# Attention with routed experts: the second half's rows of maxima are sent from ScalarE's queue

**Trace summary.** One profiled execution on the slowest core, in us unless ns is written; L12 is line 12 of the kernel. 1 busy time (PEld: TensorE's weight loads), 2 busy tenths in 40 slices (PEclk: granted clock), 3 DMA queues, 4 the chain that ended last, 5 costly groups with the idle time before them and its releaser, 6 DMA issues. The chain is left out here.

```text
span 1144.3 us, 31471 instructions
## 1 busy us (share of the span) xinstructions
PE 1001.6 (88%) x8446; PEld 614.4 (54%) x8446; DVE 824.9 (72%) x2411; ACT 747.1 (65%) x1311; POOL 634.6 (55%) x1195
## 2 busy tenths in 40 slices
PE   4589999999999999988879998749999999999875
PEld 2453333334333333333356665428888888888732
DVE  5678888888888888877689986325666666666637
ACT  4668777778777777766646764416666666666626
POOL 4327677676776677664307777752444444445344
PEclk9889999999999999988969998969999999999988
DMA  8313333333333333343061111122222222221176
GB/s 220 101 30 107 107 106 104 111 102 104 103 111 112 100 101 106 108 125 101 26 227 53 54 56 55 53 77 54 64 62 66 59 64 66 58 66 51 41 240 206
DMA packets 135606, 107.47 MB, mean 94 GB/s; under 512 B 32203, under 2 KB 127874, under 8 KB 135538
## 3 DMA queue, kind: packets, MB, share of 16 engines
q1 hardware_dynamic: 124722, 87.45, 27.2%
q0 software_dynamic: 8544, 17.78, 4.3%
q10 hardware_dynamic: 2272, 1.45, 0.5%
HBM read 55.96 MB, written 50.69 MB: 93 GB/s over the span
## 5 line engine op out<-in xcount | busy, mean ns | idle before, releaser
L1668 DVE TENSOR_REDUCE maxima<-ps 128x8 f32<-128x1024 f32 x320 | 380.4, 1222 | 89.2 <-PE ps L1228 81.8
L943 ACT ACTIVATE pT_area<-ps 128x1024 f32<-128x1024 f32 x320 | 322.4, 1023 | 86.6 <-PE ps L1260 81.6
L716 POOL TENSOR_SCALAR_AFFINE_SELECT pT_area<-pT_area 128x256 f32<-128x256 f32 (+1 forms) x448 | 187.7, 442 | 101.4 <-ACT pT_area L943 99.2
L838 POOL DMA_INDIRECT ys_dram<-quad_area,place_cur x139 | 133.3, 959 | 192.4 <-issue 135.6
L1307 PE MATMUL ps<-pT_area,quad_area 128*32 128x512 f32 (+3 forms) x2048 | 187.8, 451 | 0.6 <-POOL pT_area L716 0.6
L828 POOL DMA_INDIRECT xs_dram<-quad_area,idx_cur x128 | 123.3, 963 | 74.5 <-issue 73.3
L1260 PE MATMUL ps<-quad_area 64*128 64x256 bf16 (+3 forms) x1024 | 127.2, 304 | 26.6 <-DMA quad_area<-mT_sb 23.9
L1527 PE MATMUL ps<-quad_area 128*128 128x256 f32 (+1 forms) x456 | 129.9, 367 | 6.1 <-issue 4.2
L1228 PE MATMUL ps<-quad_area 61*128 61x128 bf16 (+2 forms) x1792 | 127.4, 241 | 4.7 <-ACT pT_area L943 2.7
L1528 PE MATMUL ps<-quad_area 128*128 128x256 f32 (+1 forms) x456 | 128.2, 363 | 0.0
L1087 ACT ACTIVATE xnT<-ps,be_cur 128x256 f32<-128x256 f32 (+1 forms) x228 | 94.6, 447 | 47.4 <-PE ps L1528 47.2
(11 more groups left out here) (237 smaller groups left out, 1524.3 us busy)
## 6 DMA issues: line engine op xcount, KB each, us to landing
qk_dram<-split_area SPq DMA_DIRECT2D x192, 128.0 KB, 2.3
quad_area<-qk_dram SPq DMA_DIRECT2D x256, 96.0 KB, 2.3
row_area<-xs_dram SPq DMA_DIRECT2D x63, 132.0 KB
pT_area<-ys_dram SPq DMA_DIRECT2D x16, 512.0 KB, 5.4
pT_area<-in_L_ffn_We SPq DMA_DIRECT2D x12, 384.0 KB, 7.9
out_dram<-pT_area SPq DMA_DIRECT2D x7, 512.0 KB, 2.9
xs_dram<-row_area SPq DMA_DIRECT2D x5, 528.0 KB, 4.1
split_area<-in_L_ffn_We SPq DMA_DIRECT2D x12, 192.0 KB, 3.6
```

What stands on the lines that cost most here:

```text
L716: return pool.affine_select(out=blocks, in_=blocks, compare_op=ALU.is_ge, fill=0.0, base=0, pattern=[[0, count], [1, P]], channel_multipli ...
L838: pool.indirect_dma_start(ys_dram, at, ys[:, ns % 2, h, :], None).then_inc(s_yst[ns % 2], 16)
L943: act.activation(pT[:, gs % 2, n, :], ps[:, bank:bank + 2, :].rearrange("p a b -> p (a b)"), ACT.Exp).then_inc(s_exp, 1)
L1668: dve.tensor_reduce(to, ps[:, bank:bank + 2, :].rearrange("p a (j k) -> p a j k", k=P), AX, ALU.max).then_inc(s_mxf, 1)
```

**Starting point.**

| | before |
|---|---|
| runs, median (lowest to highest) | 1149.8 us (1148.28 to 1150.31) |
| profiled execution: its own time | 1146.06 us |
| its span | 1144.3 us |
| PE, DVE, ACT, POOL busy | 88%, 72%, 65%, 55% |
| granted TensorE clock, mean | 0.955 |
| exponentials (line 943), ACT | 320 of them, 1023 ns mean, 322.4 us busy, 86.6 us idle before them |
| scores by key (line 1260), PE | 127.2 us busy, 26.6 us idle before them, 23.9 of it until the rows of maxima landed |

**Reference program.**

```python
# x: 16 x 512 x 128; 16 heads of 8; scores masked to the causal part
h = layernorm(x)
q, k, v = (h @ w_lat @ w_heads for each of the three)
att = softmax(where(causal, q @ k.T / sqrt(8), -inf))
x = x + layernorm((att @ v) @ w_proj + b_proj)
# then: x = x + layernorm(shared GEGLU expert + the best 2 of 12 GEGLU experts)(layernorm(x))
```

**Modification.** Both DMAs used to be issued by SyncE, one after the other, once the copy into mT_sb had signalled. Now SyncE issues the one of row half 0, and ScalarE, right behind its own copy and a wait for that copy's semaphore, issues the one of row half 1. Both raise the same semaphore as before; bytes and buffers are the same.

```diff
+        def send_maxima(engine, gs, rg):
+            slot = (gs + 1) % 4
+            engine.dma_start(qk[ROWS * rg + M_ROWS.start:ROWS * rg + M_ROWS.stop, slot, 0].rearrange("p r (q t) -> p (r q) t", t=P),
+                             mT_sb[24 * rg:24 * rg + 24, (gs + 1) % 2, :]).then_inc(s_m[slot], 16)
...
                 if present("max_rows", gs):
-                    slot = (gs + 1) % 4
                     sp.wait_ge(s_mT, g + 2)
-                    for rg in range(2):
-                        sp.dma_start(qk[ROWS * rg + M_ROWS.start:ROWS * rg + M_ROWS.stop, slot, 0].rearrange("p r (q t) -> p (r q) t", t=P),
-                                     mT_sb[24 * rg:24 * rg + 24, (gs + 1) % 2, :]).then_inc(s_m[slot], 16)
+                    send_maxima(sp, gs, 0)
...
                     act.activation(mT_sb[:, (gs + 1) % 2, :], ps[0:48, rows_bank(gs), 0:64].bitcast(BF16),
                                    ACT.Copy).then_inc(s_mT, 1)
+                    act.wait_ge(s_mT, g + 2)
+                    send_maxima(act, gs, 1)
```

**Outcome.** Run time went up by 0.78%.

| | before | after |
|---|---|---|
| median of 6 runs | 1149.68 us | 1156.69 us (1155.2 to 1159.32) |
| ratio, 95% interval | | 1.0078 [1.0059, 1.0098] |
| profiled execution: its own time, its span | 1146.06 us, 1144.3 us | 1157.36 us, 1155.6 us |
| granted TensorE clock, mean | 0.955 | 0.954 |

The change costs 7.0 us. The two profiled executions lie 11.3 us apart, since that of before was a short one of its kind; 8.7 us of it lie between the first and the last copy into mT_sb, ScalarE's copy of the rows of maxima (484.9 us before, 493.6 us after).

The account below looks back on a forecast made before the run. In the attention stretch PE was taken as over nine tenths busy, its fills tied to ScalarE's or VectorE's draining of three PSUM pairs. 44 us lost against 32 won: about 12 us slower, 1162 us, range 1138 to 1190.

Parts of the forecast that it names:

- The direction and the main cause: Attention stretch: slower, because each issue blocks ScalarE for 0.55 to 0.8 us; 1162 us, chance of slower by over 0.2% 0.69.
- In odd steps the gain is used up by the issue: Odd attention steps: a later exponential delays the next quad's fill, using up the 0.65 us PE wins at the landing.
- 20 us won: Odd steps: PE's 31 waits for the landing of the maxima end sooner; 24 us credited, cut to 20.
- the 44 us lost: All 64 steps: the part of ScalarE's 54 us of issues and waits counted as reaching the path.
- The stores behind the maxima: Projection stores behind SyncE's two issues, for which ScalarE waits 15 times: 0.8 us sooner each, 12 us won.
- What reaches the path: Attention stretch: 44 of ScalarE's 54 us delay the path, against 32 us won.
- 0.85 us per step: ScalarE, each of 64 steps: the issue at up to 0.8 us plus about 0.15 us of waiting, some 0.85 us.
- 32 us of gain: Attention stretch: 20 us from PE's landing waits plus 12 us from ScalarE's store waits, at most.
- the 0.15 us for ScalarE's wait for its own copy: ScalarE, each step: waiting for its own copy to retire adds about 0.15 us.
- The other outcome that the prediction named: ScalarE's waits for PE absorb nearly all issues, leaving the gain: about 1130 us; chance of faster by over 0.2% 0.24.

**Why the prediction was right, and which terms were off.**

**The direction and the main cause were right.** The forecast was slower, 1162 us; it became 1156.69 us, a loss of 7.0 where 12 were forecast. The cause is that ScalarE stands still while its queue issues, 0.73 us each time. The exponential behind ScalarE's copy of the maxima then starts 0.8 us later than before in odd steps, and 1.06 and 0.81 us later in the two kinds of even step. With the second half sent by ScalarE in even steps alone the kernel took 1167.27 us against 1150.04 us, a ratio of 1.0162 [1.0135, 1.0189]. The page of the Trainium skill called "Perfetto Trace Analysis", section "DMA Instruction — HWDGE (DVE, Sync)", says that the sequencer is free for its next instruction only where the profiled slice of such an issue ends; by that rule the 0.73 us slice is all lost to ScalarE, and the trace agrees: the next exponential started 0.17 us behind its end.

**In odd steps the gain is used up by the issue: right.** The prediction said that the 0.65 us that PE no longer waits for the landing would be lost again, since score tiles go through three pairs of PSUM banks in turn and a later exponential empties its pair later. PE's wait of 0.65 us for the landing became one of 0.54 us for the exponential, and the next quad's first scores started 3.18 us behind the copy, 3.16 us before. The odd step behind which no copy of ScalarE's waits for a store changed from 6.11 to 6.06 us. The sum, however, booked both sides as if they stood apart, 20 us won and the odd steps' issues within the 44 us lost. PE's waits for the landing did fall by 16.5 us, from 23.9 to 7.4 us, but nearly none of it shortened an odd step.

**The stores behind the maxima: the mechanism was right, the size a little high.** 0.8 us was credited 15 times, 12 us. Behind one odd step in four, ScalarE's copy of the projection of q waits for stores that SyncE issues after the maxima. The distance from that odd step's copy of the maxima to the next fell from 7.06 to 6.33 us, and there are twelve such steps in the repeating part: 0.73 x 12 = 8.8 us. With ScalarE sending in odd steps alone it fell by 0.86 us. With the three stores put ahead of the maxima and nothing sent by ScalarE the kernel took 1142.33 us, 7.7 us less than before, although PE's waits for the landing had grown from 23.9 to 33.0 us.

**What reaches the path: the term that was too large.** The prediction took 0.85 us per step and let 44 us of 54 count against 32 us of gain. In even steps, where nothing is given back, 0.59 and 0.66 us of the delays of 1.06 and 0.81 us stayed in the step; over the whole kernel 17.2 us for 32 issues, 0.54 us each. The rest was made up by the four exponentials behind the copy, which ran closer together: 3.77 us where they had taken 4.24 and 3.90 us. The prediction did not split its 44 us; half of them is 22 us for the even steps, 5 us more than the 17.2 us, and the forecast was 5.3 us too high. Within the 0.85 us, the 0.15 us for ScalarE's wait for its own copy added nothing: with this wait alone the ratio was 1.0002 [0.9986, 1.0018]. The odd steps' cost and gain cannot be told apart by these runs, only their balance: with ScalarE sending in odd steps alone the kernel took 1140.54 us, 9.5 us less than before. No run has an odd issue without the earlier landing that comes with it, so its price by itself stays open.

**So the measured outcome is two effects of opposite sign.** Even steps lose 17.2 us, for ScalarE's issues delay the exponentials; odd steps win 9.5 us, for SyncE's stores leave sooner; 7.7 us together, beside 7.0 us for the whole change. The other outcome that the prediction named, that ScalarE's waits absorb nearly all of the issues and the kernel takes 1130 us, did not come: ScalarE's idle time before the exponentials rose from 86.6 to 110.3 us, with the issues inside it, and PE's before the scores by key from 26.6 to 34.9 us. The 64 issues of 0.73 us are 47 us and the rise is 24 us, so about half of them fell into time in which ScalarE had stood idle before.

**What to carry to other kernels.**

An issue moved to a compute engine costs that engine its slice, here 0.73 us each time; look at what stands right behind it in that engine's order, and whether the wait that the move ends lies in the same step. Moving only those issues that end a wait (odd steps) turned a loss of 7.0 us into a gain of 9.5 us. And look first at what else stands in the full queue: to put three stores of every fourth step ahead of the maxima gave 7.7 us without loading any other engine.

**What the runs showed of the hardware.**

- Two queues issued at the same time: in the kernel after, both issues start at 409.67 us and take 0.81 us (SyncE) and 0.73 us (ScalarE); one after the other on SyncE they took 1.62 us. SyncE's was no slower for it than the 0.8 us each of before. Whether ScalarE's was, no run shows, as SyncE issued beside it each time. "DMA: Bandwidth & Descriptors" of the Trainium skill, section "Issuing engines are not separate DMA queues", says that initiating on several engines saves only the sequencer's time. The trace agrees: SyncE's issues ended 0.8 us sooner (0.81 us in place of 1.62 us).
- ScalarE's issue cost 0.73 us for this transfer of 6 KB, and 0.55 us (1.11 us for two) for a load of 512 KB each at the start: the small one was the dearer. The first of the 64 small ones took 1.72 us.
- A wait of ScalarE for its own copy, 0.19 us in the timeline, cost nothing measurable here (ratio 1.0002 [0.9986, 1.0018]): in the even step the exponential behind it started 0.28 us later, and the four of the step took 3.95 us in place of 4.24 us.
